# Attention of layers 2 and 3 in a fused eight-layer kernel: another order of the work on all engines

**Profiler page.** One profiled execution on the slowest core, in us unless ns is written; L12 is line 12 of the kernel. 1 busy time (PEld: TensorE's weight loads), 2 busy tenths in 40 slices (PEclk: granted clock), 3 DMA queues, 4 the chain that ended last, 5 costly groups with the idle time before them and its releaser, 6 DMA issues. The chain is left out here.

```text
span 2059.8 us, 32240 instructions
## 1 busy us (share of the span) xinstructions
PE 1470.2 (71%) x9677; PEld 1207.6 (59%) x9677; DVE 1257.7 (61%) x3214; ACT 559.0 (27%) x1570; POOL 343.1 (17%) x474
## 2 busy tenths in 40 slices
PE   4759999999999650000135787777789888859998
PEld 2338888888888540000013555555577777748887
DVE  5866676677677477947574555565533555555554
ACT  2322121212212130000000444444443444533332
POOL 4740000000000010000011323232211101032221
PEclk9669999999999755555556778888889999979999
DMA  5532121111112231050623444345322111100000
GB/s 176 178 111 47 26 51 30 48 40 37 48 29 50 78 101 22 0 102 0 184 77 83 117 116 134 107 105 124 78 64 74 35 36 37 31 18 20 20 20 16
DMA packets 176315, 137.63 MB, mean 67 GB/s; under 512 B 16818, under 2 KB 170243, under 8 KB 173892
## 3 DMA queue, kind: packets, MB, share of 16 engines
q1 hardware_dynamic: 158864, 119.75, 22.2%
q10 hardware_dynamic: 17396, 17.23, 3.0%
HBM read 100.87 MB, written 36.06 MB: 66 GB/s over the span
## 5 line engine op out<-in xcount | busy, mean ns | idle before, releaser
L704 DVE TENSOR_TENSOR moa_oe<-moa_mask,moa_ogT 128x1024 fp32r<-128x1024 bf16 x128 | 155.4, 1225 | 36.7 <-PE moa_k_ps L93 33.6
L91 PE MATMUL moa_k_ps<-moa_w_out_hi,moa_oe 128*128 128x256 f32 x512 | 150.6, 294 | 13.6 <-DVE moa_oe L704 13.6
L1126 PE MATMUL warp_t_ps<-ident,warp_entry 128*128 128x128 f32 x1 | 0.5, 474 | 220.9 <-DVE warpb_hit L1109 220.9
L92 PE MATMUL moa_k_ps<-moa_w_out_lo,moa_oe 128*128 128x256 f32 x512 | 144.2, 282 | 0.0
L93 PE MATMUL moa_k_ps<-moa_w_out_hi,moa_oe 128*128 128x256 f32 x512 | 143.9, 281 | 0.0
L1777 PE MATMUL L_b_ps<-L_v,L_pT 128*128 128x128 f32 x1024 | 134.4, 280 | 2.4 <-ACT L_pT L1659 2.4
L1645 ACT ACTIVATE L_xnT<-L_a_ps 128x256 f32<-128x256 f32 x32 | 12.3, 384 | 437.0 <-PE L_a_ps L1715 437.0
L1126 PEld LDWEIGHTS warp_t_ps<-ident,warp_entry 128*128 128x128 f32 x1 | 0.2, 181 | 221.2 <-DVE warpb_hit L1109 221.2
L1777 PEld LDWEIGHTS L_b_ps<-L_v,L_pT 128*128 128x128 f32 x1024 | 123.6, 193 | 6.1 <-ACT L_pT L1659 3.6
L1451 POOL TENSOR_TENSOR L_att<-L_masked,L_mask_add 128x512 f32<-128x512 f32 x64 | 88.0, 1385 | 217.8 <-DVE L_masked L1548 217.8
L1521 DVE COPY L_pT<-L_r_ps 128x512 f32<-128x512 f32 x64 | 44.0, 687 | 114.5 <-PE L_r_ps L1767 114.1
(11 more groups left out here) (323 smaller groups left out, 3848.5 us busy)
## 6 DMA issues: line engine op xcount, KB each, us to landing
bounce<-L_rel SPq DMA_DIRECT2D x64, 258.0 KB, 4.2
moa_mask<-chosen SPq DMA_DIRECT2D x32, 512.0 KB, 5.9
L_shifted<-bounce SPq DMA_DIRECT2D x64, 256.0 KB, 4.1
ret_staged_values<-in_w_value_dram ACTq DMA_DIRECT2D x8, 512.0 KB, 3.8
ret_staged_outputs<-in_w_out_dram ACTq DMA_DIRECT2D x8, 512.0 KB, 4.0
ret_cT<-in_ctxT_pairs_dram SPq DMA_DIRECT2D x16, 256.0 KB, 2.8
L_x<-x_after SPq DMA_DIRECT2D x32, 128.0 KB, 2.1
L_cT<-in_ctxT_pairs_dram SPq DMA_DIRECT2D x32, 128.0 KB, 2.4
```

What stands on the lines that cost most here:

```text
L91: pe.matmul(out, x_hi, w_hi, start=first, stop=False)
L92: pe.matmul(out, x_hi, w_lo, start=False, stop=False)
L704: dve.tensor_tensor(oe[e % 2][:, :, :, :].rearrange("p a m s -> p a (m s)"), mask[:, e, :, :].rearrange("p m s -> p (m s)").unsqueeze(1).t ...
```

**Starting point.**

| | us |
|---|---|
| median of the three runs (2059.02 to 2062.03) | 2060.23 |
| the profiled execution, its own time | 2061.65 |
| its span, first to last instruction | 2059.8 |

**Computes.**

```
# layer 2
content = einsum('bthd,bThd->bhtT', q + r_w_bias, k)
pe = (sinusoid_reversed @ Wp + bp).reshape(b, kv_t, NUM_HEADS, HEAD_DIM)
rel = relative_shift(einsum('bthd,bThd->bhtT', q + r_r_bias, pe))
attn = (content + rel) / sqrt(HEAD_DIM)
attn = attn * mask - 1e10 * (1 - mask)
out = einsum('bhtT,bThd->bthd', softmax(attn), v) @ Wo + bo
# layer 3
scores = einsum('bhqd,bhkd->bhqk', q, k) / sqrt(HEAD_DIM)
out = einsum('bhqk,bhkd->bhqd', softmax(scores), v) @ Wo + bo
```

**Patch.** The new steps on all engines, the new uses of `a_ps` and `b_ps` and the waits that go with them. A step for b = -2 (`ahead` alone) takes the place of the first batch's separate calls. In layer 2, queries, keys, values and relative scores of batch b+2 move into step b; the scores of b+1 are now the first thing of step b. `weigh_values` has its four groups in a run (layer 2 with a pair of relative scores between), in layer 3 one step later than before. The odd heads' keys move from DVE to ACT.

```diff
+        if relative:
+            xT_at, oT_at, v_at, out_at = b_ps[:, 0:D], b_ps[:, D:2 * D], a_ps[:, 0:D], b_ps[:, 0:D]
+        else:
+            xT_at, oT_at, v_at, out_at = a_ps[:, 0:D], a_ps[:, 0:D], b_ps[:, 0:D], b_ps[:, 0:D]
...
# SP, step b: tail's store and residual, x and context of b+3, mask of b+2, then
+                    if ahead and relative:
+                        write_group(b, u, 0)
+                        write_group(b, u, 1)
+                        write_group(b, u, 2)
+                        read_group(b, u, 0)
+                        write_group(b, u, 3)
+                        read_group(b, u, 1)
+                        read_group(b, u, 2)
+                        read_group(b, u, 3)
...
# POOL, step b: inverse_root(b + 2), add_mask 0 to 3, bias_residual(b) (layer 3: b - 1)
# DVE, keys: even heads only; the odd ones on ACT:
+                def copy_odd_keys(n):
+                    act.wait_ge(qk_done, after(n + 1))
+                    act.wait_ge(s_done, after(n * 4))
+                    for t in range(DT):
+                        last = act.activation(kz[:, t, 1, :], a_ps[:, D + t * S:D + t * S + S], ACT.Identity,
+                                              bias=k_bias[:, t:t + 1], scale=k.pair_mask[:, 1:2])
+                    last.then_inc(k_ready_act, 1)
...
# DVE, step_relative(b), in order: statistics(b+2); maxima(b-1, 3); mask_add(b); copy_transposed(b-1, 1);
#  normalize(b+2); add_relative(b, 0); times_mask(0); copy_transposed(b-1, 3); add_relative(1);
#  times_mask(1); keys(b+1); maxima(b, 0); add_relative(2); maxima(b, 1); over_sums(b-1); times_mask(2);
#  add_relative(3); times_mask(3); values(b+1); maxima(b, 2); result(b-1)
# DVE, step_plain(b): keys(b+1); over_sums(b-1); statistics(b+2); copy_transposed(b, 1); maxima(b+1, 0);
#  normalize(b+2); values(b+1); maxima(b+1, 1); result(b-1); maxima(b+1, 2); copy_transposed(b, 3); maxima(b+1, 3)
# ACT, step_relative(b): copy_x(b+2); exponentials(b, 3); copy_queries(b+2); copy_transposed(b, 2);
#  copy_odd_keys(b+2); relative_out(0), (1) of b+2; exponentials(b+1, 0); relative_out(2), (3);
#  copy_outputs(b); exponentials(b+1, 1); copy_transposed(b+1, 0); exponentials(b+1, 2)
# ACT, step_plain(b): exponentials(b, 1); copy_transposed(b-1, 2); exponentials(b, 2); copy_queries(b+1);
#  copy_odd_keys(b+1); exponentials(b, 3); copy_transposed(b, 0); copy_outputs(b-1); exponentials(b+1, 0); copy_x(b+2)
...
                     def relative_out(r):
-                        act.wait_ge(rel_done, after(b * 4 + (r + 5)))
-                        act.wait_ge(rel_written[r], after(b * 16 + 16))
-                        act.wait_ge(att_ready, after(b * 4 + (r + 1)))
+                        act.wait_ge(rel_done, after(b * 4 + (r + 9)))
+                        act.wait_ge(rel_written[r], after(b * 16 + 32))
+                        act.wait_ge(att_ready, after(b * 4 + (r + 5)))
...
                 def step_relative(b, u, ahead=True, front=True, middle=True, tail=True):
                     nu = 1 - u
                     if front:
+                        scores(b + 1)
+                    if ahead:
+                        transpose_x(b + 2)
+                    if middle:
+                        if front:
+                            pe.wait_ge(rel_out, after(b * 4 + 8))
+                        transpose_probabilities(b, 1)
+                        transpose_probabilities(b, 2)
+                    if ahead:
+                        queries_and_keys(b + 2, u)
+                    if middle:
+                        transpose_probabilities(b, 3)
+                        if ahead:
+                            pe.wait_ge(xT_ready, after(b + 3))
+                        weigh_values(b, u, 0)
+                        weigh_values(b, u, 1)
+                    if ahead:
+                        relative_scores(b + 2, 0)
+                    if middle:
+                        weigh_values(b, u, 2)
+                        weigh_values(b, u, 3)
+                    if ahead:
+                        relative_scores(b + 2, 1)
+                    if middle:
+                        transpose_outputs(b)
+                    if ahead:
+                        project_values(b + 2, u)
+                    if front:
+                        if ahead:
+                            pe.wait_ge(rel_out, after(b * 4 + 11))
+                        transpose_probabilities(b + 1, 0)
+                    if middle:
+                        project_outputs(b)
...
# PE, step_plain(b): queries_and_keys(b+1); weigh_values(b-1, 0 to 3); transpose_probabilities(b, 0), (b, 1);
#  scores(b+1); transpose_outputs(b-1); project_values(b+1); transpose_probabilities(b, 2); transpose_x(b+2);
#  transpose_probabilities(b, 3); project_outputs(b-1)
```

More of the change, by code:

```diff
@@ L1407, in step @@
                 def step(b, u, ahead=True, front=True, middle=True, tail=True):
                     nu = 1 - u
-                    more = not isinstance(b, int) or b + 3 < B
+                    more = not isinstance(b, int) or -2 < b < B - 3
                     b_less = not isinstance(b, int) or b + 2 < B
[L1411 to L1429, removed]
@@ L1434, in step @@
                             load_residual(b + 1, nu)
-                    if front and relative and middle and b_less:
+                    if ahead and more:
+                        sp.wait_ge(ln.xn_ready, after(b + 2))
+                        load_x(b + 3, nu)
+                        sp.wait_ge(v_done, after(b + 2))
+                        load_context(b + 3, nu)
+                    if middle and relative and b_less:
                         sp.wait_ge(masked_ready, after(b * 4 + 4))
                         load_mask(b + 2, u)
+                    if ahead and relative:
[7 more added lines that the diff above has]
+                        read_group(b, u, 3)
+                step(-2, 0, front=False, middle=False, tail=False)
                 in_three_phases(sp, step)
@@ L1459, in step @@
                     if middle and relative:
[L1460 to L1465, removed]
+                        for g in range(4):
+                            add_mask(g)
+                        bias_residual(b, u)
+                    if tail and not relative:
+                        bias_residual(b - 1, 1 - u)
                 k.prime(pool)
@@ new lines, in step_plain, with maxima @@
+                def step_plain(b, u, ahead=True, front=True, middle=True, tail=True):
+                    nu = 1 - u
+                    def maxima(r):
+                        heads = slice(4 * r, 4 * r + 4)
+                        dve.wait_ge(s_done, after(b * 4 + (r + 5)))
+                        dve.wait_ge(prob_ready, after(b * 4 + (r + 1)))
+                        dve.tensor_reduce(nmax[:, heads], s_ps[r][:, :, :], AX.X, ALU.max, negate=True).then_inc(max_ready, 1)
+                    if front:
+                        keys(b + 1)
+                    if tail:
+                        over_sums(b - 1)
+                    if ahead:
+                        statistics(b + 2, u)
+                    if middle:
+                        copy_transposed(b, 1)
+                    if front:
+                        maxima(0)
+                    if ahead:
+                        normalize(b + 2, u)
+                    if front:
+                        values(b + 1, nu)
+                        maxima(1)
+                    if tail:
+                        result(b - 1, nu)
+                    if front:
+                        maxima(2)
+                    if middle:
+                        copy_transposed(b, 3)
+                    if front:
+                        maxima(3)
@@ L1540, in _ @@
                     dve.tensor_scalar(q_bias[:, :], bq[:, :], SCALE, None, ALU.mult).then_inc(setup, 1)
[L1542 to L1590, removed]
@@ L1625, in _ @@
-                in_three_phases(dve, step_relative if relative else step_plain)
+                in_three_phases(dve, step)
             @block.scalar
@@ L1720, in queries_and_keys @@
                     pe.wait_ge(xT_ready, after(n + 1))
+                    if relative:
+                        pe.wait_ge(v_ready, after(n))
                     for off, wt, src in ((0, wq, xnT), (D, wk, cT[v_])):
```

304 lines of the change are left out of this document (170 added, 134 removed).

**Forecast.** Layer 2 was taken as bound by a chain of engine hops with PE idle, then slow. Layer 2's 14 x (23.05 - 14.0) = 126.7, layer 3's 34.2 and 5 sum to 165.9; 2061.65 - 165.9 - 1.4 gives 1894 us (1880 to 1912).

**Outcome.** New time over old: 0.9833, so faster.

The changed kernel takes **2025.53 us** (2025.34 to 2026.36) against 2059.62 for the kernel before beside it: a ratio of 0.9833, 95% interval 0.9816 to 0.985. It is faster by 34 us where 166 were forecast, and outside the range. Its profiled execution took 2025.68 us with a span of 2023.8.

A forecast was written before the change was run, and what follows sets the result against it.

The forecast's parts named there:

- The waits of SP are met: SP's queue, layer 2: loads wait for events several microseconds back, reads only for writes of the same batch; no cost added.
- only in another order: SP's queue: same transfers per batch, no DMA added; DMA's 10.4 us per batch fit in 14.
- the first had the reads themselves late: Layer 2's shifted scores arrive 2.5 us late in each step, 35 us in all, so 1929 us; chance 0.17.
- The clock: PE's clock was taken as 1.00 in layer 2, as in layer 3 before; otherwise 4.8 us more per batch.
- its second rival: PE's clock in layer 2 still falls for 9.6 us per batch, 67 us in all, so 1961 us; chance 0.10.
- The chain of layer 2: Layer 2's successive work on DVE, ACT and PE between ends of `over_sums`: 13.95 us, taken as 14.0 per batch.
- The collision of `times_mask(3)` with POOL's sum: DVE in layer 2: `times_mask(3)` may cost up to 1.38 us instead of 0.68, outside the chain.
- PE's relative pair: One pair of relative scores on PE in layer 2: 2.48 us at half clock, taken as 1.24 at full clock.
- The round trip: Layer 2's write and read through DRAM, 4.1 us each: shifted scores there at 6.2 us, wanted at 6.4 to 7.0.
- Layer 3: PE's sum decides layer 3's step: 11.0 us per batch instead of 13.44, saving 34.2 us over 14 steps.
- The sum: Whole kernel: 126.7 us from layer 2, 34.2 from layer 3 and 5 from the ends, together 165.9 us saved.
- the ends: Start and end of layer 2: between 0 and 9 us more gained, taken as 5.

The follow-up runs named there:

- the last two versions: x ahead of the writes with layer 2's reads 1 to 3 spread between SP's small issues: whole output projection 1888.71 us, half of it left out 1885.65 us.
- the last run: Kernel with x ahead of the writes, layer 2's reads spread between SP's small issues, and half of layer 2's output projection left out: 1885.65 us.

**Why the prediction was wrong.**

**The step that failed** is one sentence on SP: "The waits of SP are met: its loads of x, context and mask wait for events that lie several microseconds back when it comes to them". The events do lie back; the load does not wait for them. It stands behind the store, and the store behind reads that wait for writes to land. The prediction walked through the calls of PE, DVE, ACT and POOL; SP's it took as met one by one. It compared the reads' arrival with DVE's need of them, but never x's arrival: SP issues x of b+3 only after DVE has ended step b, and DVE wants it as the first thing of step b+1, so at once. From the diff, the order of SP's step and a landing of 4.1 us, a wait of several microseconds could have been forecast. What the runs showed in place of "met" is a wait of 8.7 us in each step, 23.84 us from store to store instead of 14.0.

The prediction says that SP issues the same transfers "only in another order", and does not price that order. It was the order that cost. Before, SP's step began with x, ahead of its writes:

```profile
1217.48 0.33 SPq L1388 DMA_DIRECT2D L_x<-x_after  x1
...
1228.71 3.68 SPq L1418 DMA_DIRECT2D bounce<-L_rel  x4
```

By the program that load is for the statistics at 1249.2, some 32 us later. The change put x behind the reads and the store; the version with x ahead of the writes puts it back ahead of them. None of the rivals had the late x either: the first had the reads themselves late, which cost nothing here.

**The clock** followed from that wait. The prediction's 1.00 holds where x is early; its second rival, half clock from small feeds, is not what happened. The Trainium skill, page "TensorE: Matmul & The Clock Gate", section "A second HAM failure mode: psum-queue depth-cycling", tells of short idle times between matmul groups that make the clock swing. With x early PE still waits 0.2 to 0.4 us in each step, and the window over 13 steps shows 1.00, so at that size of waits the rule does not show; as changed, PE starts at 0.50 after waits of some 8 us.

**The chain of layer 2** was right in its course and 0.45 us too long: 13.95 forecast, 13.50 measured in the last two versions. The over-sized terms are ACT's. The prediction added durations; in a run of instructions the next one starts before the last has ended. The chain in the last run's timeline, from one end of `over_sums` to the next:

```profile
1246.47 0.42 DVE L1544 TENSOR_TENSOR L_o_norm<-L_b_ps,L_rtotal 128x256 f32<-128x256 f32 x1
...
1248.12 0.60 ACT L1726 ACTIVATE L_rel<-L_r_ps 128x512 f32<-128x512 f32 x1 [0.22 <-DVE L_att L1567]
1248.62 0.38 ACT L1690 ACTIVATE L_oT<-L_b_ps 128x256 f32<-128x256 f32 x1
1248.88 1.27 ACT L1684 ACTIVATE L_prob<-L_att,L_nmax 128x128 f32<-128x128 f32 x4
1250.05 0.59 ACT L1717 ACTIVATE L_pT<-L_r_ps 128x512 f32<-128x512 f32 x1
1250.53 1.27 ACT L1684 ACTIVATE L_prob<-L_att,L_nmax 128x128 f32<-128x128 f32 x4
...
1251.93 0.65 PE L1856 MATMUL L_r_ps<-ident,L_prob 128*128 128x128 f32 x4 [0.19 <-ACT L_prob L1684]
...
1257.59 2.05 PE L1866 MATMUL L_b_ps<-L_v,L_pT 128*128 128x128 f32 x16
...
1259.68 0.26 DVE L1541 RECIPROCAL L_rtotal<-L_b_ps 128x16 f32<-128x16 f32 x1 [0.16 <-PE L_b_ps L1866]
1259.97 0.42 DVE L1544 TENSOR_TENSOR L_o_norm<-L_b_ps,L_rtotal 128x256 f32<-128x256 f32 x1
```

From 1246.89 to 1260.39 the links take 1.23 us on DVE (1.36 forecast), 3.68 on ACT (4.13), 7.71 on PE (7.65), 0.71 on DVE (0.66), and 0.17 at two changes of engine (0.15 at three). ACT's 0.60, 0.38, 1.27 and 0.59 are 0.50, 0.26, 1.17 and 0.48 from start to start: 0.43 less in four hops. The other differences cancel. The collision of `times_mask(3)` with POOL's sum came as told, 1.27 us, and lies outside these links.

**PE's relative pair** was taken at 1.24 us from a run at half clock; at full clock, with x ahead of the writes, it is 1.07 from start to start. The halves of the value products beside it gave that back: 1.88 and 2.05 in the last run, where 1.79 and 1.95 were taken.

```profile
1254.93 1.14 PE L1831 MATMUL L_r_ps<-L_pz,L_qrT 32*128 32x256 f32 x8
1256.00 2.05 PE L1862 MATMUL L_b_ps<-L_v,L_pT 128*128 128x128 f32 x16
```

**The round trip** was right, with a margin. Its transfers took no longer when x came early: the DMA share went from 0.44 (as changed) to 0.76, and the median landings stayed at 4.7 us for a write and 3.7 for a read. The Trainium skill, page "DMA: Bandwidth & Descriptors", section "Latency and other measured facts", gives the memory's access time as ten times longer at high load. These runs hardly test that: as changed the transfers come in stretches (a share of 0.54 to 0.89 from 1331 to 1341.4, nothing from 1323 to 1331), so the load that each one meets differs less than the two means.

**Layer 3** was right: 10.52 instead of 11.0, since each of the two projections costs 0.86 or 0.87 us from start to start where the prediction took its duration of 1.13. PE's timeline as changed:

```profile
1648.52 1.03 PE L1785 MATMUL L_b_ps<-L_wv,L_cT 128*128 128x256 f32 x4
1649.39 0.60 PE L1831 MATMUL L_r_ps<-ident,L_prob 128*128 128x128 f32 x4
...
1650.48 1.03 PE L1797 MATMUL L_b_ps<-L_wo,L_oT 128*128 128x256 f32 x4
1651.34 1.05 PE L1774 MATMUL L_a_ps<-L_xnT,L_wq 128*128 128x128 f32 x8
```

**The sum.** With x early the two stages give 14 x (23.05 - 13.56) + 14 x (13.44 - 10.52) = 174 us, and 170 were measured (2058.09 beside it, to 1887.66): the ends give nothing, where 5 were forecast. The forecast of 166 fits this program with one load elsewhere, in part by luck: the steps of the two stages were taken too long by 14 x 0.44 and 14 x 0.48, 13 us, and the ends too good by 8.

**What to carry to other kernels.**

Walk the queue that issues the transfers like any engine: list its instructions in order with what each waits for, and for every load ask when it is issued and how soon its reader comes, first of all for a reader that opens a step. A load that waits for nothing is late all the same behind transfers that wait for a round trip; put it ahead of them, or have another engine issue it. Where a change reorders a queue, compare each load's old place with its new one. In a chain add distances from start to start, and use a duration only for the last link on each engine, whose end the next engine waits for.

**What the runs showed that was not expected.**

The queue that only issues transfers can come close to being a bound of its own. With x ahead of the writes SP's round has waits for writes to land, reads, and five small issues of 2.8 or 2.9 us from store to next write. With half of the projection left out its first write came 0.9 us after its copy, and DVE waited for the reads; with the reads between the loads that wait went from 8.7 us in eleven steps to 0.8. A shorter time didn't come of it, so that SP's round sets the step is not shown. PE, the chain and SP's round lie within some tenths of a microsecond of each other there, and two executions of the same kernel differ as much: one shows DVE waiting 2.4 us in eleven steps for the reads, the other 8.7.
